# Neighbour sum of a graph network: eight pairs to a group, one mask, eight PSUM areas and one TensorE signal for each group

## The edit

The 232 pairs form 29 groups of eight. VectorE makes the masks of a whole group (16 masks, 2,000 elements on each partition) in one operation, into one of two buffers; the masks of the first two groups are made ahead of the clearing of `agg`. Each of two PSUM areas holds eight sums. TensorE signals once, after the group's last matmul, and VectorE then does the group's eight adds and makes the mask of the group after next. The ring of gathered rows holds three groups (24 pairs), and GpSimd waits once a group for a slot.

```diff
-    RING, OB, ZB = 12, 4, 4
+    GP, SLOTS_G = 8, 3
+    NGP = NPAIR // GP
+    RING = SLOTS_G * GP
...
-        onehot = [ph.sb(f"onehot{b}", [128, KC, P]) for b in range(OB)]
-        ps_sum = [ph.ps(f"sum{b}", [128, D]) for b in range(ZB)]
+        onehot = [ph.sb(f"onehot{b}", [128, GP, KC, P]) for b in range(2)]
+        ps_sum = [ph.ps(f"sum{b}", [128, GP, D]) for b in range(2)]
...
         def _(pool):
             for n in range(NPAIR):
-                if n >= RING:
-                    pool.wait_ge(summed, n - RING + 1)
+                g = n // GP
+                if n % GP == 0 and g >= SLOTS_G:
+                    pool.wait_ge(summed, g - SLOTS_G + 1)
...
         def _(pe):
             for n in range(NPAIR):
-
-                pe.wait_ge(masked, n + 1)
+                g, j = n // GP, n % GP
+                if j == 0:
+                    pe.wait_ge(masked, g + 1)
+                    if g >= 2:
+                        pe.wait_ge(added, 1 + (g - 1) * GP)
                 pe.wait_ge(got_in[n % RING], (n // RING + 1) * 16 * KC)
                 for u in range(KC):
-                    last = pe.matmul(ps_sum[n % ZB][0:P, :], onehot[n % OB][:, u, :], got[:, n % RING, u, :],
+                    last = pe.matmul(ps_sum[g % 2][0:P, j, :], onehot[g % 2][:, j, u, :], got[:, n % RING, u, :],
                                      start=(u == 0), stop=(u == KC - 1))
-                last.then_inc(summed, 1)
+                if j == GP - 1:
+                    last.then_inc(summed, 1)
 
         @block.vector
         def _(dve):
+            def mask(g):
+                dve.tensor_tensor(onehot[g % 2][:, :, :, :].rearrange("p j u d -> p (j u) d"),
+                                  k.iota[:, 0:P].unsqueeze(1).to_broadcast([128, GP * KC, P]),
+                                  k.pair_dst[:, g * GP:(g + 1) * GP, :].rearrange("p j u -> p (j u)").unsqueeze(2)
+                                  .to_broadcast([128, GP * KC, P]), ALU.is_equal).then_inc(masked, 1)
+
+            mask(0)
+            mask(1)
             dve.memset(k.agg[:, :, 0:D], 0.0).then_inc(added, 1)
-
...
+            for g in range(NGP):
+
+                for j in range(GP):
+                    n = g * GP + j
+                    tile = dve.value_load(k.pair_tile[0:1, n:n + 1], min_val=0, max_val=T - 1)
+                    if j == 0:
+                        dve.wait_ge(summed, g + 1)
+                    dve.wait_ge(added, 1 + n)
+                    dve.tensor_tensor(row(k.agg, tile, 0, D), ps_sum[g % 2][0:P, j, :], row(k.agg, tile, 0, D), ALU.add).then_inc(added, 1)
+                if g + 2 < NGP:
+                    mask(g + 2)
```

More of the change, by code:

```diff
@@ L683, in sum_neighbours @@
 def sum_neighbours(nc, k):
-    RING, OB, ZB = 12, 4, 4
+    GP, SLOTS_G = 8, 3
+    NGP = NPAIR // GP
+    assert NGP * GP == NPAIR
+    RING = SLOTS_G * GP
     with Phase(nc, "sum") as ph:
         got = ph.sb("got", [128, RING, KC, D])
-        onehot = [ph.sb(f"onehot{b}", [128, KC, P]) for b in range(OB)]
-        ps_sum = [ph.ps(f"sum{b}", [128, D]) for b in range(ZB)]
+        onehot = [ph.sb(f"onehot{b}", [128, GP, KC, P]) for b in range(2)]
+        ps_sum = [ph.ps(f"sum{b}", [128, GP, D]) for b in range(2)]
         got_in = ph.sems("got_in", RING)
@@ L713, in _ @@
                                      start=(u == 0), stop=(u == KC - 1))
-                last.then_inc(summed, 1)
+                if j == GP - 1:
+                    last.then_inc(summed, 1)
         @block.vector
         def _(dve):
-            dve.memset(k.agg[:, :, 0:D], 0.0).then_inc(added, 1)
[L720 to L734, removed]
+            def mask(g):
[3 more added lines that the diff above has]
+                                  .to_broadcast([128, GP * KC, P]), ALU.is_equal).then_inc(masked, 1)
```

## The computation

```python
x = x + _L0_gnn_ref(_layernorm(x), src, dst, ...)
# in _L0_gnn_ref:
neigh = jax.ops.segment_sum(node_feats[src], dst, num_segments=n)
h = (1.0 + eps) * node_feats + neigh
...
```

## Where the time went without the edit

| | |
|---|---|
| median of 3 runs | 2748.08 us (2743.93 to 2749.64) |
| profiled execution, its own time | 2750.26 us |
| its span in the profile | 2748.4 us |
| neighbour sum, first gather to last add | 185.29 to about 776.23 us |
| GpSimd busy in the whole span | 1097.9 us (40%) |
| VectorE busy | 1332.8 us (48%) |
| TensorE busy | 2053.5 us (75%) |

### Profiler output for the unedited kernel

The page is one execution under the profiler, slowest core; times in us unless marked ns, Lnnn a source line. Parts: engine busy times, 40 slices in busy tenths (PEclk is TensorE's granted clock), DMA queues, the critical chain, the costliest instruction groups (busy, mean ns, idle before and its releaser), DMA issues. The chain is left out here.

```text
span 2748.4 us, 41012 instructions
## 1 busy us (share of the span) xinstructions
PE 2053.5 (75%) x9596; PEld 1505.2 (55%) x9596; DVE 1332.8 (48%) x3326; ACT 943.0 (34%) x3343; POOL 1097.9 (40%) x1138
## 2 busy tenths in 40 slices
PE   0127777776779659995147999999999979969990
PEld 0014444444446649994144666666666665559990
DVE  3533333333322662222737999999999951031111
ACT  0000000000023402322235777777777735413330
POOL 0027777777710014552005666666666400012220
PEclk9986656566679559997578999999999989979995
DMA  2133333333310128995113333333333400035542
GB/s 76 74 114 105 105 105 105 105 105 105 104 44 0 49 97 306 351 352 188 51 47 85 89 88 88 87 89 89 89 88 88 64 28 19 19 129 183 178 149 97
DMA packets 212759, 298.00 MB, mean 108 GB/s; under 512 B 61032, under 2 KB 159118, under 8 KB 212235
## 3 DMA queue, kind: packets, MB, share of 16 engines
q0 software_dynamic: 53760, 146.87, 18.5%
q1 hardware_dynamic: 155392, 144.41, 16.5%
q10 hardware_dynamic: 3540, 5.96, 0.6%
HBM read 265.14 MB, written 32.00 MB: 108 GB/s over the span
## 5 line engine op out<-in xcount | busy, mean ns | idle before, releaser
L1764 POOL DMA_INDIRECT msg_got<-y_dram,msg_rec x464 | 449.2, 968 | 381.7 <-DMA msg_rec<-recs 263.8
L712 PE MATMUL sum_ps_sum<-sum_got,sum_onehot 128*125 128x256 f32 x928 | 418.4, 600 | 173.7 <-DMA sum_got<-xn_dram,pair_src 169.1
L701 POOL DMA_INDIRECT sum_got<-xn_dram,pair_src x464 | 446.1, 961 | 193.1 <-issue 140.1
L712 PEld LDWEIGHTS sum_ps_sum<-sum_got,sum_onehot 128*125 128x125 f32 x928 | 242.4, 288 | 349.6 <-issue 230.0
L1834 ACT ACTIVATE msg_part<-msg_got,msg_rec 128x64 f32<-128x64 f32 x1392 | 354.8, 332 | 2.6 <-DMA msg_got<-y_dram,msg_rec 2.5
L1260 POOL DMA_INDIRECT ffn_run_rows<-xn_dram,ffn_token x96 | 99.0, 1031 | 536.5 <-POOLq L77 261.4
L723 DVE TENSOR_TENSOR agg<-sum_ps_sum,agg 125x256 f32 x232 | 98.6, 425 | 380.9 <-PE sum_ps_sum L712 380.9
L1217 ACT ACTIVATE ffn_run_hid<-ffn_run_ps_h,cols 128x128 f32<-128x128 f32 x512 | 145.8, 368 | 390.4 <-PE ffn_run_ps_h L1166 390.4
L1786 PE MATMUL msg_ps_z<-msg_msg,msg_onehot_ea 128*125 128x256 f32 x928 | 261.8, 405 | 16.4 <-DVE msg_msg L1914 16.4
L1166 PEld LDWEIGHTS ffn_run_ps_h<-ffn_run_rows_t,ffn_run_w 128*128 128x128 f32 x2048 | 246.7, 194 | 9.5 <-DVE ffn_run_rows_t L1244 3.4
L1166 PE MATMUL ffn_run_ps_h<-ffn_run_rows_t,ffn_run_w 128*128 128x128 f32 x2048 | 248.3, 278 | 2.8 <-DVE ffn_run_rows_t L1244 2.1
(11 more groups left out here) (305 smaller groups left out, 2622.1 us busy)
## 6 DMA issues: line engine op xcount, KB each, us to landing
ffn_run_w<-in_L_ffn_w SPq DMA_DIRECT2D x128, 512.0 KB, 6.4
ffn_run_w<-in_L_ffn_Wd SPq DMA_DIRECT2D x32, 1024.0 KB, 5.6
xn_dram<-xn_sb SPq DMA_DIRECT2D x15, 625.0 KB
sum_got<-xn_dram,pair_src POOLq DMA_INDIRECT x464, 2.7
msg_got<-y_dram,msg_rec POOLq DMA_INDIRECT x464
ffn_combine_got<-ffn_results SPq DMA_DIRECT2D x10, 625.0 KB
msg_rec<-recs SPq DMA_DIRECT2D x232, 16.0 KB, 1.8
recs<-edges_rec SPq DMA_DIRECT2D x1, 3320.3 KB
```

What stands on the lines that cost most here:

```text
L701: pool.indirect_dma_start(got[:, n % RING, u, :], None, k.xn_dram, bass.IndirectOffsetOnAxis(ap=k.pair_src[:, n, u:u + 1].bitcast(U32), ax ...
L712: last = pe.matmul(ps_sum[n % ZB][0:P, :], onehot[n % OB][:, u, :], got[:, n % RING, u, :], start=(u == 0), stop=(u == KC - 1))
L1764: pool.indirect_dma_start(got[s][:, u, :, :].rearrange("p k v -> p (k v)"), None, k.y_dram, bass.IndirectOffsetOnAxis(ap=rec[s][:, u, SRC: ...
```

## On the chip

The kernel now needs 1.6% more time.

The kernel takes 2789.86 us (median of 8 runs, 2787.58 to 2794.18) against 2747.35 us before (8 runs): a ratio of 1.0157, 95% interval 1.0146 to 1.0168, so about 42 us slower. The profiled execution after the change has a span of 2792.3 us, 43.9 us more than before.

What follows compares the result with a forecast made beforehand. The prediction took GpSimd's issue of 464 gathers to bound the neighbour sum, its beat unchanged. It added about 4 us for the adds at the end: 2748 + 4 = 2752 us, range 2744 to 2759.

Steps and rivals of the forecast that it cites:

- GpSimd's beat: Neighbour sum: 0.95 us a gather plus 0.30 us gap, about 2.5 us a pair, was to stay unchanged.
- VectorE's longer masks: Neighbour sum: eight adds and one 2,000-element mask (at most 3.4 us) fit into a group's 20 us, so masks come in time.
- the right rival: Neighbour sum: long masks hold GpSimd up, 2 us for each of 29 groups, some 58 us, 2806 us; any slower result 0.33.
- GpSimd's gathers set the end of the sum: Neighbour sum: GpSimd, issuing 464 gathers with 446.1 us busy and 140.1 us idle, sets the end; TensorE and VectorE follow.
- the larger ring: Neighbour sum: more room for gathered rows could return at most the 0.9 us that GpSimd waited for TensorE.
- Seven more adds in a row at the end: End of the sum: the last group's adds wait for its last matmul; 0.45 to 1.2 us each, 3 to 8 us, likely about 4.
- the loading of the tile number: Adds at the sum's end: at most 0.78 us each, read from the mask-to-add row with TensorE ready.
- the first gather's stall: Start of the sum: first gather took 7.57 us during the 5.39 us memset; stall moves some us, its length stays.

## Afterwards

### Why the prediction was wrong

The change made the kernel 42 us slower (2747.35 to 2789.86 us) because the group masks, each one VectorE operation of 2.23 us for eight pairs, hold up GpSimd's gathers. The prediction said 2752 us, no clear change.

**Main cause, shown.** A mask compares two tensors that both lie in SBUF. Two of the 29 group masks are made ahead of the loop. Beside each of the 27 inside it, the one gather that started while the mask ran took 1.8 to 2.9 us instead of 0.95 and ended 0.82 us after the mask, 27 times out of 27; together 41.5 us. With one input of the mask moved to PSUM, and masks of the same 2.23 us, 53 gathers started inside masks of the loop, none was held, and the kernel took 2749.34 us, as before the change within the interval. With the grouping kept but one short mask a pair again, it took 2756.42 us. With only the masks grouped and all else as before, it took 2776.39 us. The Trainium skill, "SBUF — State Buffer", section "Who interferes with whom", says that a VectorE instruction with two SBUF inputs contends with a GpSimd instruction that reads SBUF. The trace agrees (27 of 27 gathers, whose row numbers lie in SBUF).

**The step that failed: that GpSimd's beat, 0.95 us for a gather and 0.30 us of gap, 2.5 us a pair, would stay as it was.** The prediction let VectorE's longer masks matter only by whether they are ready in time, and put their hold on the gathers at nothing. Measured, the same 464 gathers took 36.6 us more. It did name the right rival, that long masks could hold GpSimd, with 58 us at 2 us for each of 29 masks. It set it aside because 97.3 us of short masks had left the gathers' median at 946 ns. That was no evidence, for two reasons. First, a median of 464 does not see 29 long gathers: it is 946 ns after the change too, while the mean rose from 961 to 1040 ns. Second, the short masks had hardly been tried. VectorE followed TensorE, TensorE the gathers' landing, so nearly all short masks began while a gather was already running, most of them 0.4 to 0.9 us after its start, and none of these gathers was lengthened, the stalled first one of the sum aside. Only 29 gathers started inside a short mask, 24 of them in its last 0.11 us, at no cost. The trace before held the counterexample in the other five; this is one:

```profile
568.12 0.42 DVE L729 TENSOR_TENSOR sum_onehot<-iota,pair_dst 128x250 f32<-128x250 f32 x1
568.19 1.17 POOL L701 DMA_INDIRECT sum_got<-xn_dram,pair_src  x1 [0.30 <-issue]
```

It ends 0.82 us after its mask, as all 27 held gathers of the loop do after the change. The five cost 0.8 us together. A mask of 2.23 us is longer than the 1.25 us from one gather's start to the next, so some gather has to start inside it.

**That GpSimd's gathers set the end of the sum: right.** From the first gather to the next phase it took 39.6 us more in the profiles, and 36.6 of them lie between the first gather's start and the last one's end. The VectorE time saved (32.6 us of masks) gave nothing back.

**That the larger ring returns at most 0.9 us: right.** GpSimd's wait for TensorE went from 0.9 us to none.

**Seven more adds in a row at the end, 3 to 8 us, likely 4: right in size.** They stand 0.76 us apart, 5.3 us together. For the loading of the tile number between them the prediction allowed at most 0.78 us, from a gap that it read as one with TensorE ready. That gap ended with TensorE's signal; between these adds it is 0.34 us. But the gap to the next phase, which waited for TensorE's queue, shrank from 4.42 to 1.27 us; so all that follows the last gather grew by only 3.1 us. That TensorE's own way to the next phase passes behind the added row of adds is the likely reason; it was not tried.

**That the first gather's stall, beside the clearing of the sums, keeps its length: wrong, by 4 us to the good.** The first gather had taken 6.6 us more than 0.95; now the first two lose 2.6 us, beside the two masks made ahead. The clearing did not hold gathers in the new order: the four that started in it took 0.95 us each. What made the first gather 7.57 us long before the change, when it started 0.91 us ahead of the clearing, is not settled. With this the gathers' 36.6 us add up: 41.5 us lost to the loop's masks, less the 0.8 us that the short masks had cost, less 4.0 us at the start, is 36.7 us.

### What to carry to other kernels

Before merging small operations on an engine with time to spare, look at where their inputs lie and at what another engine does beside them: an operation that holds the other engine and is longer than its beat hits it every time (27 of 27 here), where short ones may slip between. Read the mean, the maximum and single rows of the engine that sets the pace, not its median, and look in the trace for the one time the two fall together. Where two inputs in SBUF were the trouble here, one of them in PSUM cured it without changing the operation's length (2.23 us in both). It only brought back the old time, though: the change had saved work on VectorE, which did not set the end.

### What the runs showed of the hardware that was not expected

A held gather ends 0.82 us after the mask that held it, against 0.95 us from start to end undisturbed. So a gather that starts in the last 0.13 us of a mask loses nothing.

The hold was seen in one direction only, on a gather that starts while a mask already runs. After the change 22 of the loop's 27 masks began beside a gather that was already running, one of them only 0.03 us after the gather's start; these gathers took 0.95 us all the same, and the masks were no longer than the others (2.23 to 2.24 us).

Short operations behind one another can hold as one long one, but need not. With the grouping kept and short masks, the first 16 masks were issued in a row; 0.41 us each, they took only 5.36 us together, so they overlap:

```profile
184.94 5.36 DVE L727 TENSOR_TENSOR sum_onehot<-iota,pair_dst 128x250 f32<-128x250 f32 x16 [0.63 <-DVEq L73]
```

```profile
185.39 1.30 POOL L705 DMA_INDIRECT sum_got<-xn_dram,pair_src  x1 [52.10 <-ACTq L73]
186.99 4.13 POOL L705 DMA_INDIRECT sum_got<-xn_dram,pair_src  x1 [0.31 <-issue]
```

The second gather was not let in between two of them: it ended at 191.12, 0.82 us after the last. The first one was: it ended at 186.68, with most of the row still to come. What makes the difference is not settled.
